# Layer-norm shift on GpSimd, transform buffers for each filter order, and second-stage weights prepared between the stages

### What does this kernel compute?

```python
def reference(...):
...
    def _L0_attn_a_ref(x, proj_w, proj_b, filter_time):
...
        p = (jnp.einsum('bld,de->ble', x, proj_w) + proj_b).reshape(B, L, order + 1, D)
        v = p[:, :, 0, :]
        for stage in range(order):
            vf = jnp.fft.rfft(v, n=fft_size, axis=1)
            ff = jnp.fft.rfft(filter_time[stage], n=fft_size, axis=1)
            conv = jnp.fft.irfft(vf * ff, n=fft_size, axis=1)[:, :L, :]
            v = conv * p[:, :, stage + 1, :]
        return v

    def _L0_attn_b_ref(x, W_in, b_in, conv_w, conv_b, W_x, b_x, W_dt, b_dt, A_log, D, W_out, b_out):
...
        xz = x @ W_in + b_in
        xh, z = jnp.split(xz, 2, axis=-1)
        xc = jnp.transpose(xh, (0, 2, 1))
        xc = jax.lax.conv_general_dilated(xc, conv_w, ..., feature_group_count=d_inner)
        xh = jax.nn.silu(jnp.transpose(xc + conv_b[None, :, None], (0, 2, 1)))
        A = -jnp.exp(A_log)
        Bmat = (xh @ W_x + b_x)[..., d_state:]
        delta = jax.nn.softplus(xh @ W_dt + b_dt)
        # per step: h = exp(d_t A) h + d_t b_t u_t, output h.sum(-1)
...
        y = jnp.swapaxes(ys, 0, 1) + xh * D
        y = y * jax.nn.silu(z)
        return y @ W_out + b_out
...
    x = x + _L0_attn_a_ref(_layernorm(x, axis=-1), ...)
    x = x + _L0_ffn_ref(_layernorm(x, axis=-1), ...)      # down(silu(gate) * up), 256 -> 768 -> 256
    x = x + _L0_attn_b_ref(_layernorm(x, axis=-1), ...)
    x = x + _L0_ffn_ref(_layernorm(x, axis=-1), ...)
    return x
```

### What does the change do?

The shift of each layer norm moves from VectorE to GpSimd, right behind the power (the mean is stored negated, so that one multiplication does it). `fold`, `quarters_in`, `prod` and their semaphores exist once for each filter order. To make room, `W_in`, `W_dt`, `W_out` and the diagonal matrices of the short convolution's taps live in the second stage's memory: they are loaded and prepared at the seam, after the last use of the first stage's inputs, and the taps are made on ScalarE and no longer on GpSimd. The tables of the setup, the front and the second stage have other slots, those of the first stage's repeated part (other than the shift, which has none now) stay, and the second stage's PSUM banks are assigned anew.

```diff
-SETUP_PE = dict(filt=(-34, -27), ffn=(8, 8, 10, 12, 16, 17, 17, 19, 20, 21, 21))
-SETUP_ACT = dict(odd=(-44, -28), repeat=(-17, 13), wp=(-36, -32), ffn=(7, 8, 9, 10, 12, 13, 14, 16, 16, 19, 20), w_in=30)
-SETUP_POOL = dict(taps=22)
-SETUP_DVE = dict(fold=(-35, -19), join=(-29, -5), wp=(-32, -32), scale=(4, 5, 15), ffn=(7, 8, 8, 9, 15, 16, 17, 17), w_in=37)
-LAST_AT = (0, 0, 0, 0, 0, 0, 0, 0, 1, 1, 5, 12, 14, 16, 18, 19, 19, 22, 24, 29, 32, 32, 32, 36, 37, 40, 44, 47, 47, 49, 49, 49,
...
+SETUP_PE = dict(filt=(-47, -25), ffn=(5, 7, 10, 12, 16, 16, 16, 18, 19, 20, 20))
+SETUP_ACT = dict(odd=(-44, -21), repeat=(-17, 19), wp=(-40, -37), ffn=(7, 8, 9, 10, 12, 13, 14, 17, 17, 20, 21), b_out=24)
+SETUP_DVE = dict(fold=(-35, -19), join=(-23, -10), wp=(-32, -32), scale=(2, 3, 14), ffn=(7, 8, 8, 9, 16, 16, 17, 18), b_out=37)
...
-FRONT_PE = dict(turn0=16, in_=(18, 26, 33, 36, 36, 40, 40, 40), conv=(41, 44, 45, 50), step=(52, 78, 80, 84), b=78)
-FRONT_ACT = dict(apply0=13, turned0=14, put_in=(22, 27, 34, 35, 36, 39, 42, 42), put_conv=(42, 42, 42, 44), silu=51, pre=(54, 73, 78),
-                 b=78, exp=(54, 77, 78), onep=(61, 77, 79), log=(77, 78, 79))
-FRONT_POOL = dict(scale0=44, fix=(70, 72), du=(74, 75))
-FRONT_DVE = dict(moment0=1, shift0=5, pads=16, split0=13, lost=(74, 75, 77), delta=(77, 77))
...
+FRONT_PE = dict(turn0=18, in_=(19, 27, 35, 38, 38, 43, 43, 43), conv=(43, 48, 49, 53), step=(56, 79, 82, 88), b=79)
+FRONT_ACT = dict(apply0=14, turned0=14, put_in=(22, 27, 35, 36, 37, 41, 44, 44), put_conv=(44, 44, 44, 47), silu=55, pre=(57, 74, 79),
+                 b=78, exp=(57, 78, 79), onep=(64, 78, 80), log=(78, 79, 80), w_in=3, taps=4)
+FRONT_POOL = dict(scale0=47, fix=(71, 72), du=(76, 76))
+FRONT_DVE = dict(moment0=1, shift0=1, pads=18, split0=11, lost=(75, 76, 78), delta=(78, 82), w_in=4)
...
-POOL_AT = dict(scale0=-29, fix=(-5, -3, 0, 7), du=(-2, -2, 9, 14), scale1=47, gate_y=(21, 28, 32, 40))
-DVE_AT = dict(moment0=-32, shift0=-30, pads=-25, delta=(-6, -3, 1, 10), skip=(11, 21, 30, 38), residual=(39, 40, 41, 43), moment1=44,
-              shift1=45, hidden=(61, 61, 62, 62, 63, 63), residual4=(66, 68, 69, 69), lost=(-9, -6, -2, 3), split=(-26, 49))
...
+POOL_AT = dict(scale0=-26, fix=(-6, -3, 2, 7), du=(-2, -1, 11, 18), scale1=45, gate_y=(16, 24, 33, 40))
+DVE_AT = dict(moment0=-32, shift0=-28, pads=-24, delta=(-6, -3, 1, 8), skip=(13, 21, 30, 38), residual=(39, 40, 40, 43), moment1=43,
+              shift1=48, hidden=(61, 61, 62, 62, 63, 63), residual4=(66, 66, 68, 69), lost=(-9, -5, -2, 3), split=(-26, 50))
...
-            nc.vector.tensor_scalar(moments[:, :, 0:1], merged[:, :, 0:1], 0.5, None, ALU.mult).then_inc(done, 1)
+            nc.vector.tensor_scalar(moments[:, :, 0:1], merged[:, :, 0:1], -0.5, None, ALU.mult).then_inc(done, 1)
...
-        def row_scale(moments):
-
-            return nc.gpsimd.tensor_tensor(moments[:, :, 2:3], moments[:, :, 1:2], neg_half[:].unsqueeze(2), ALU.pow)
+        def scale_and_shift(pool, moments, shift, scaled, shifted, count):
+
+            nc.gpsimd.tensor_tensor(moments[:, :, 2:3], moments[:, :, 1:2], neg_half[:].unsqueeze(2), ALU.pow).then_inc(scaled, 1)
+            pool.wait_ge(scaled, count + 1)
+            nc.gpsimd.tensor_tensor(shift, moments[:, :, 0:1], moments[:, :, 2:3], ALU.mult).then_inc(shifted, 1)
 
...
-        w_in_parts = [sb(f"w_in_{part}", [P, KD, 2 * DI], F32R) for part in ("hi", "lo")]
...
-        w_dt = sb("w_dt", [P, KI, DI])
...
-        w_out = sb("w_out", [P, KI, D])
...
-        tap_diag = sb("tap_diag", [P, KI, TAPS, P])
...
-            fold = sb("fold", [P, 2, 2, 2 * D], F32, work)
-            quarters_in = sb("quarters_in", [P, RES, 2 * D], F32, work)
-            prod = sb("prod", [P, 2, RES, 2 * D], F32, work)
+            fold, quarters_in, prod = two("fold", [P, 2, 2, 2 * D]), two("quarters_in", [P, RES, 2 * D]), two("prod", [P, 2, RES, 2 * D])
...
-            filt = tap_diag[:].rearrange("p k j n -> p (k j n)").rearrange("p (s r c) -> p s r c", s=ORDER, r=RES)
+            filt = quarters_in[1][:].rearrange("p r n -> p (r n)").rearrange("p (s r c) -> p s r c", s=ORDER, r=RES)
...
+            w_in_parts = [sb(f"w_in_{digits}", [P, KD, 2 * DI], F32R, work) for digits in ("hi", "lo")]
+            w_dt = sb("w_dt", [P, KI, DI], F32, work)
+            w_out = sb("w_out", [P, KI, D], F32, work)
+            tap_diag = sb("tap_diag", [P, KI, TAPS, P], F32, work)
...
+            w_in = b_all[:, 0:4, :].rearrange("p s n -> p (s n)").rearrange("p (k n) -> p k n", k=KD)
...
-            z_bank = (0, 2, 1, 1)
...
+            z_bank = (1, 0, 0, 2)
...
-                eng.wait_ge(small_loaded, 16 * 8)
+                eng.wait_ge(small_loaded, 16 * 6)
+                eng.wait_ge(conv_w_loaded, 16)
                 eng.wait_ge(b_out_loaded, 16)
-                eng.wait_ge(s_taps, KI * TAPS)
-                eng.wait_ge(w_in_low, 1)
                 eng.wait_ge(a_negated, 1)
...
+                        sp.dma_start(w_in, a["L0_attn_b_W_in"].rearrange("(k p) n -> p k n", p=P)).then_inc(w_in_loaded, 16)
+                        sp.dma_start(w_dt[:], a["L0_attn_b_W_dt"].rearrange("(k p) n -> p k n", p=P)).then_inc(wide_loaded, 16)
+                        sp.dma_start(w_out[:], a["L0_attn_b_W_out"].rearrange("(k p) n -> p k n", p=P)).then_inc(wide_loaded, 16)
...
+                            pe.wait_ge(w_in_low, 1)
...
+                            pe.wait_ge(s_taps, KI * TAPS)
...
+                    if s == FRONT_ACT["taps"]:
+                        act.wait_ge(x1_ready, B * TT)
+                        for k in range(KI):
+                            for j in range(TAPS):
+                                nc.scalar.activation(tap_diag[:, k, j, :], ident[:], ACT.Identity, scale=conv_w[:, k, j:j + 1]).then_inc(s_taps, 1)
+                    if s == FRONT_ACT["w_in"]:
+                        act.wait_ge(w_in_loaded, 16)
+                        nc.scalar.copy(w_in_parts[0][:], w_in).then_inc(w_in_high, 1)
...
-                        elif n == 0:
-                            act.wait_ge(spec_mul, b * 8 + s * 4)
-                        nc.scalar.copy(quarters_in[:, r, :], ps_c[dft_bank[s][n]][:]).then_inc(odd_put, 1)
+                        elif n == 0 and not at(b, 0):
+                            act.wait_ge(spec_mul[s], b * 4)
...
-                def setup_a(s):
-                    if s == SETUP_POOL["taps"]:
-                        pool.wait_ge(conv_w_loaded, 16)
-                        pool.wait_ge(filt_done, ORDER)
-                        for k in range(KI):
-                            for j in range(TAPS):
-                                nc.gpsimd.tensor_scalar(tap_diag[:, k, j, :], ident[:], conv_w[:, k, j:j + 1], None, ALU.mult).then_inc(s_taps, 1)
...
-                    row_scale(moments_a[p][:, w]).then_inc(ln_rstd_a[w], 1)
+                    scale_and_shift(pool, moments_a[p][:, w], shift_a[p][:, w], ln_rstd_a[w], ln_shifted_a[w], b)
...
-                def ln_shift_a(b, p, w):
-                    dve.wait_ge(ln_rstd_a[w], b + 1)
-                    nc.vector.scalar_tensor_tensor(shift_a[p][:, w], moments_a[p][:, w, :, 0:1], -1.0, moments_a[p][:, w, :, 2:3],
-                                                   ALU.mult, ALU.mult).then_inc(ln_shifted_a[w], 1)
...
-                    n = b * ORDER + s
-                    dve.wait_ge(odd_put, n * 2 + 2)
-                    dve.wait_ge(dft_done, n * RES + RES)
-                    if not (at(b, 0) and s == 0):
-                        dve.wait_ge(spec_ready, n * 2)
-                    fold_residues(ps_c[dft_bank[s][1]][:], ps_c[dft_bank[s][3]][:], quarters_in[:, 2], quarters_in[:, 3], fold, spec_folded)
+                    dve.wait_ge(odd_put[s], b * 2 + 2)
+                    dve.wait_ge(dft_done[s], b * RES + RES)
+                    if not at(b, 0):
...
+                    if s == FRONT_DVE["w_in"]:
+                        dve.wait_ge(w_in_high, 1)
+                        nc.vector.tensor_tensor(w_in_parts[1][:], w_in, w_in_parts[0][:], ALU.subtract).then_inc(w_in_low, 1)
```

More of the change, by code:

```diff
@@ L70 @@
[L70 to L75, removed]
@@ new lines @@
+FRONT_SP = dict(load=7, second=18, rows=95)
+FRONT_PE = dict(turn0=18, in_=(19, 27, 35, 38, 38, 43, 43, 43), conv=(43, 48, 49, 53), step=(56, 79, 82, 88), b=79)
[3 more added lines that the diff above has]
+FRONT_DVE = dict(moment0=1, shift0=1, pads=18, split0=11, lost=(75, 76, 78), delta=(78, 82), w_in=4)
@@ new lines @@
+PE_AT = dict(turn0=-28, in_=(-26, -25, -25, -24, -23, -23, -23, -22), conv=(-21, -21, -19, -17), step=(-14, -11, -7, -2), b=-9,
+             z=(10, 20, 28, 36), out=(38, 38, 38, 41), turn1=47, gate=(49, 50, 55, 55, 56, 56), up=(57, 59, 59, 60, 62, 62),
+             down=(63, 63, 64, 65))
+ACT_AT = dict(apply0=-26, turned0=-26, put_in=(-23, -22, -22, -22, -21, -21, -19, -19), put_conv=(-16, -16, -15, -12), silu=-12,
```

(99 more changed lines are left out.)

115 lines of the change are left out of this document (46 added, 69 removed).

### Where does the old version spend its time?

The page is one execution under the profiler, slowest core; times in us unless marked ns, Lnnn a source line. Parts: engine busy times, 40 slices in busy tenths (PEclk is TensorE's granted clock), DMA queues, the critical chain, the costliest instruction groups (busy, mean ns, idle before and its releaser), DMA issues. The chain is left out here.

```text
span 3002.6 us, 38407 instructions
## 1 busy us (share of the span) xinstructions
PE 2711.7 (90%) x13060; PEld 2073.9 (69%) x13060; DVE 2403.5 (80%) x2643; ACT 1534.0 (51%) x2392; POOL 1843.4 (61%) x984
## 2 busy tenths in 40 slices
PE   5899999999997976999999999999999999999978
PEld 4677787777776654676676776766766767667666
DVE  6888888888887179788788797887887978878892
ACT  3122212212221466757767667577576675775861
POOL 3333233333333078778788787887787877877890
PEclk8899999999999988999999999999999999999989
DMA  3000000000000111111021021010210210101100
GB/s 125 8 28 15 14 14 28 14 14 28 14 15 7 42 64 64 47 31 57 22 79 57 22 79 50 29 58 22 78 58 22 78 50 29 64 20 65 57 15 14
DMA packets 58240, 120.12 MB, mean 40 GB/s; under 512 B 8018, under 2 KB 35668, under 8 KB 58068
## 3 DMA queue, kind: packets, MB, share of 16 engines
q1 hardware_dynamic: 57268, 116.85, 11.2%
q10 hardware_dynamic: 800, 1.08, 0.1%
HBM read 100.62 MB, written 17.30 MB: 39 GB/s over the span
## 5 line engine op out<-in xcount | busy, mean ns | idle before, releaser
L1457 POOL TENSOR_TENSOR drive<-b_all,du 128x1024 f32<-128x1024 f32 x512 | 1236.7, 2430 | 292.2 <-DVE state L1698 281.2
L1698 DVE TENSOR_TENSOR_SCAN state<-pd,drive 128x1024 f32<-128x1024 f32 x512 | 1157.5, 2279 | 242.9 <-ACT pd L1248 99.3
L1248 ACT ACTIVATE pd<-delta,a_neg 128x511 f32<-128x511 f32 x1024 | 659.2, 681 | 254.3 <-DVE state L1698 254.1
L789 PE MATMUL py<-ident,state 128*128 128x128 f32 x4096 | 537.4, 282 | 116.4 <-DVE state L1698 87.5
L789 PEld LDWEIGHTS py<-ident,state 128*128 128x128 f32 x4096 | 481.6, 146 | 226.4 <-DVE state L1698 106.6
L1416 POOL TENSOR_TENSOR prod<-prod 128x512 f32<-128x512 f32 x128 | 236.1, 1869 | 477.9 <-DVE prod L1615 477.9
L956 PE MATMUL pm<-xh,w_dt 128*128 128x512 f32 x512 | 232.8, 599 | 26.7 <-ACT xh L1281 26.7
L1207 ACT COPY quarters_in<-pc 128x512 f32<-128x512 f32 x64 | 37.5, 585 | 411.7 <-PE pc L658 411.7
L926 PE MATMUL pm<-m_hidden,tap_diag 128*128 128x512 f32 x512 | 227.7, 592 | 0.0
L956 PEld LDWEIGHTS pm<-xh,w_dt 128*128 128x128 f32 x512 | 95.3, 191 | 129.5 <-issue 127.1
L1073 PE MATMUL pm<-wd,m_hidden 128*128 128x256 f32 x768 | 179.2, 393 | 1.1 <-DVE m_hidden L1742 1.1
(11 more groups left out here) (165 smaller groups left out, 4840.0 us busy)
## 6 DMA issues: line engine op xcount, KB each, us to landing
b_all<-b_mid SPq DMA_DIRECT2D x128, 512.0 KB, 6.0
x_in<-in_L_attn_a_x SPq DMA_DIRECT2D x16, 512.0 KB, 4.0
x_mid<-x_res SPq DMA_DIRECT2D x16, 512.0 KB, 2.9
x_front<-x_mid SPq DMA_DIRECT2D x16, 512.0 KB, 4.5
x_back<-x_mid SPq DMA_DIRECT2D x16, 512.0 KB, 4.2
out_x<-x_back SPq DMA_DIRECT2D x16, 512.0 KB, 3.2
tap_diag<-in_L_attn_a_filter_time ACTq DMA_DIRECT2D x1, 1024.0 KB, 6.7
hidden<-in_L_attn_b_W_in SPq DMA_DIRECT2D x1, 1024.0 KB, 4.8
```

The source lines that it names most:

```text
L789: mm = nc.tensor.matmul(ps_y[:, t * P:(t + 1) * P], state[u % STATES][:, j, t * P:(t + 1) * P], ident[:], start=(g == 0 and j == 0 and t = ...
L1248: e = nc.scalar.activation(decay[u % 2][:, j, 1:], delta[:, k, 1:], ACT.Exp, scale=a_neg[:, k, n:n + 1])
L1457: nc.gpsimd.tensor_tensor(drive[u % DRIVES][:], b_all[:, g * GN:(g + 1) * GN, :], du[:, k, :].unsqueeze(1).to_broadcast([P, GN, L]), ALU.m ...
L1698: nc.vector.tensor_tensor_scan(state[u % STATES][:].rearrange("p g n -> p (g n)"), decay[u % 2][:].rearrange("p g n -> p (g n)"), drive[u ...
```

### How long did it take before?

| what | before |
|---|---|
| median of the times | 3003.37 us |
| time of the profiled execution, its span | 3004.35 us, 3002.6 us |
| TensorE busy | 2711.7 us (90%) |
| VectorE busy | 2403.5 us (80%) |
| GpSimd busy | 1843.4 us (61%) |
| ScalarE busy | 1534.0 us (51%) |
| mean granted clock of TensorE | 0.962 of full speed |
| W_in (1024 KB), issue to landing | 4.8 us |

### Faster or slower?

New time over old: 0.9885, so faster.

The kernel after the change takes 2968.93 us (median; 2968.03 to 2970.03) against 3003.28 us, a ratio of 0.9885 with a 95% interval of 0.9868 to 0.9902. The profiled execution has a span of 2967.2 us, against 3002.6 us.

What follows compares the result with a forecast made beforehand. TensorE was taken as the nearest thing to a limit, fed by a ring of VectorE, GpSimd and ScalarE. 3003 - 13 (second stage) - 4 (start) + 5 (seam) = 2991 us; range 2968 to 3013 us.

Steps and rivals of the forecast that it cites:

- a ring of the other engines: Both stages: VectorE, GpSimd and ScalarE feed TensorE, the nearest thing to a limit; only a few per cent can be won.
- The size of the hold: Second stage: the shift, held beside GpSimd work, takes about 2.2 us of VectorE per batch, 35 us over 16.
- How much of it counts: Second stage: since VectorE idles too, a third to a half of the saving, about 0.8 us per batch: minus 13 us.
- GpSimd's price for the shift: Second stage: one more 128x4 operation on GpSimd, at most the 1.01 us of its power, probably much less.
- The first stage: First stage: convolution slots unchanged, second set of buffers removes no wait that ends last: no gain.
- The start: Start: tap products on GpSimd and the low part of W_in (2.7 us) leave: minus 4 us.
- The seam: Between the stages: W_in and tap work returns, TensorE has feed-forward work for most of that: plus 5 us.
- The 8 us: Seam: up to 8 us of ScalarE for sixteen tap products, taken from 2.07 us for 1024 columns of normalisation.
- The strongest way to the other side: Shift only filled idle time, second stage gives nothing; taps and W_in cost plus 12 us: 3015 us; chance of slower 0.21.
- the discount on the hold: Second stage: only a third to a half of VectorE's saving from the shift was counted, minus 13 us of 35.

### Why was the prediction right in direction and too small?

The main cause of the measured gain is one small operation. In the second stage VectorE's shift of a layer norm, 128x4, was held for 2.2 us in each of 13 of the 16 sequences, while GpSimd worked on its products, in a stretch in which VectorE set the pace. With the shift on GpSimd alone, and nothing else changed, the kernel took 2977.4 us against 3005.0 us; with a spare operation left in its place on VectorE it took 3006.0 us. There was a second way to take away most of the same loss: with all the rest of the change, and the shift and the power ahead of it in their old places, the kernel took 2981.5 us against 3004.6 us, though the shift was still held for 1.9 us. The change does both, and the gains do not add up; which of the new slots and banks do their part stays open.

Point by point:

- What bounds the kernel. The prediction took TensorE as the nearest thing to a limit, fed by a ring of the other engines, and concluded that only a few per cent could be won. The size of the whole, 1.15%, fits that. But the average over the stage hid that VectorE sets the pace where the shift stands.
- The size of the hold. It was read as about 2.2 us for each sequence, 35 us over 16. The size of one hold is right: the held shift takes 2.23 us, and VectorE's busy time fell by (1194.33 - 1168.65) / 12 = 2.14 us for a sequence with the shift alone moved. The count of 16 is not: only 13 sequences have the hold, which makes 28 us by these 2.14 us.
- How much of it counts. This step failed: "I count a third to a half of the saving, about 0.8 us per batch: minus 13 us", with the reason that VectorE idles too. Measured with the shift alone moved it is 2.17 us for a sequence, all of the hold, and 28.4 us from the first scan to the end. VectorE's idle time, 17% of the repeated part, lies elsewhere in a sequence. Around the hold VectorE was busy 5.00 of 5 us in five windows in a row (2131 to 2156 us), and TensorE, behind it, only 2.31 of 5 us in the window of the hold. The average over the stage did not show it.
- The other slots and banks. The prediction put them at nothing without a reason: it had no term for them. With the shift on GpSimd they give 0.36 us more for a sequence, and the second stage gains 33.5 us in place of 28.4. With the shift left on VectorE, and the power in its old slot, they give 1.82 us for a sequence.
- GpSimd's price for the shift. At most 1.01 us was allowed, "probably much less". It is 0.20 us.
- The first stage. "Nothing" was right: 58.04 and 58.06 us for a sequence, and no run changed it: the shift alone moved left it at 58.07 us, and the second set of transform buffers removed no wait there.
- The start. Minus 4 us was forecast, for the tap products and the low part of W_in that leave it; 6.4 us came. In the kernel before the low part of W_in takes 3.38 us on VectorE at 85.25 us, not 2.7, and the next fold behind it starts at 89.78 us, in the kernel after at 84.40; 3.3 of these 5.4 us are there already when TensorE starts its second forward transform, at 65.53 instead of 68.79 us. The runs split it in part: with the whole change but the shift on VectorE the first store came 3.3 to 3.5 us earlier than in the kernel before, with the shift alone moved 0.9 us earlier, with both 6.4 us. So the moved setup by itself gave about what was forecast, and the shift on GpSimd gave 2.9 to 3.1 us on top of it, for which the prediction had no term here. Which piece of the setup gave its part was not tried.
- The seam. Plus 5 us was forecast for the work that returns between the stages, 4.3 us came, and in the way that was told: 1.90 us for the copy of W_in (up to 4 allowed) and 4.78 us for the tap products (up to 8 allowed) on ScalarE ahead of the first normalisation, for which TensorE waits 4.05 us. The 8 us did not follow from its row: 2.07 us for 1024 columns make 4.1 us for sixteen products of 128 columns. The low part of W_in took 2.29 us of VectorE here, and nothing waited for it.
- The strongest way to the other side, that the shift was only filling idle time, did not come about; the work between the stages, priced there at 12 us, cost a third of that.

The sum of the forecast, -13 - 4 + 5 = -12 us, stands against -33.5 - 6.2 + 4.3 = -35.4 us of the span (6.2 of the 6.4 us of the start are left at the thirteenth store). Of the miss of some 23 us the discount on the hold makes 28.4 - 13 = 15.4 us, the missing term for the other slots and banks 5.1 us, and the start 2.2 us. That the measured 2968.93 us still lies just inside the stated range, 2968 to 3013 us, is owed to the width of the range and not to the sum.

### What carries over to other kernels?

When a tiny operation has a mean several times its shortest time, look up where its long ones stand, and whether its engine is full there. If windows of a few us around it show no idle time, expect the whole hold to count, whatever the average over the stage says; here 2.17 of about 2.1 to 2.2 us did. What it costs belongs to the order of the work: in another order the same operation on VectorE cost 0.71 us for a sequence. A wait on TensorE with a fall of its clock behind it marks such a place, but the clock need not be part of the price. Do not judge the entries of a schedule that was set as a whole one at a time: one entry of the new slots, carried over by itself, made this kernel 17.6 us slower.

### What did the runs show of the hardware that was not expected?

- A fall of TensorE's granted clock to half (1.2 GHz) for 3.4 us in each sequence cost nothing that could be measured: with it 119.45 us, without it 119.46 us for a sequence.
- An operation of 128x4 on GpSimd costs 0.20 us as a multiplication and 1.01 us as a power.
- How long a VectorE operation is held goes by the GpSimd operation beside it and not by its own size: 128x4 elements, which alone take 0.14 us, took up to 2.30 us, about as long as one GpSimd product of 128x1024 (2.43 us in the mean).
- The hold fell on operations with two inputs in SBUF: of 128x512 with both in SBUF the mean was 1.14 us, with one of them in PSUM 0.67 us. Many of them are still held in the kernel after.
